# Two of x's loads on ScalarE's queue, and the feed-forward weights loaded behind W_q

**Profiler page.** One profiled execution on the slowest core, in us unless ns is written; L12 is line 12 of the kernel. 1 busy time (PEld: TensorE's weight loads), 2 busy tenths in 40 slices (PEclk: granted clock), 3 DMA queues, 4 the chain that ended last, 5 costly groups with the idle time before them and its releaser, 6 DMA issues.

```text
span 253.9 us, 6568 instructions; the slowest of 8 cores (249.0 to 253.9 us)
## 1 busy us (share of the span) xinstructions
PE 233.6 (92%) x2527; PEld 155.3 (61%) x2527; DVE 168.8 (66%) x444; ACT 135.2 (53%) x224; POOL 79.8 (31%) x105
## 2 busy tenths in 40 slices
PE   1999969999999999899879888999999999999995
PEld 1797548888749586545436554665555555566554
DVE  3741330378936799787798999979989978532223
ACT  4585220012485573853445554566776676757762
POOL 4003000000006074796998632363122221212210
PEclk9999997999999999999999999999999999999999
DMA  6999981000000271831732720300000000000002
GB/s 167 267 262 293 267 289 76 17 4 0 3 1 0 68 193 52 223 88 37 188 92 68 194 58 22 89 3 3 3 3 3 0 3 3 4 0 4 3 0 83
DMA packets 21136, 19.87 MB, mean 78 GB/s; under 512 B 8050, under 2 KB 20082, under 8 KB 20978
## 3 DMA queue, kind: packets, MB, share of 16 engines
q1 hardware_dynamic: 21070, 19.45, 27.7%
q10 hardware_dynamic: 36, 0.00, 0.0%
HBM read 10.37 MB, written 0.52 MB: 43 GB/s over the span
## 4 chain that ended last, share of the span: by engine, by line
PE 53%; DVE 20%; SPq 10%; DMA 8%; ACT 5%; issue 3%; DVEq 0%; ACTq 0%
PE ps L969 12%; PE ps L1109 11%; PE ps L1052 10%; PE ps L1125 9%; DVE pm L803 7%; DMA region_k<-in_wq_a 6%; SPq L323 4%; PE ps L1186 3%; DVE region_p L768 3%; PE ps L948 2%; DVE ps L800 2%; PE ps L1025 2%; DVE region_p L780 1%; PE ps L1031 1%; DVE region_p L776 1%
## 5 line engine op out<-in xcount | busy, mean ns | idle before, releaser
L665 ACT ACTIVATE region_p<-ps 128x1024 f32<-128x1024 f32 (+3 forms) x96 | 69.1, 772 | 41.4 <-PE ps L1109 41.4
L803 DVE TENSOR_REDUCE pm<-ps 128x1 f32<-128x512 f32 (+2 forms) x116 | 71.1, 649 | 9.4 <-PE ps L1052 7.0
L1052 PE MATMUL ps<-region_k,qst 96*32 96x512 bf16 (+3 forms) x640 | 49.0, 353 | 6.3 <-DVE pm L803 3.4
L465 POOL TENSOR_TENSOR region_p<-region_p,seen 128x128 int32<-128x128 int32 x64 | 28.5, 455 | 74.7 <-ACT region_p L665 74.6
L1109 PE MATMUL ps<-qst,region_k 98*128 98x256 bf16 (+7 forms) x384 | 38.5, 242 | 0.9 <-ACT region_p L665 0.4
L1125 PE MATMUL ps<-region_p,vu 128*17 128x256 f32 (+7 forms) x768 | 38.3, 317 | 0.0
L1109 PEld LDWEIGHTS ps<-qst,region_k 98*128 98x128 bf16 x384 | 29.3, 97 | 13.2 <-ACT region_p L665 5.3
L1052 PEld LDWEIGHTS ps<-region_k,qst 96*32 96x32 bf16 x640 | 13.9, 94 | 25.7 <-DVE pm L803 12.3
L1125 PEld LDWEIGHTS ps<-region_p,vu 128*17 128x17 f32 x768 | 19.9, 97 | 15.5 <-issue 1.8
L800 DVE CUSTOM_DVE_ANT_0 ps<-ps,masks 128x128 f32<-128x128 f32 (+3 forms) x44 | 21.5, 495 | 3.6 <-PE ps L1052 3.1
L418 POOL TENSOR_TENSOR region_p<-region_p,region_r 128x1024 f32<-128x1024 f32 x4 | 9.5, 2366 | 41.7 <-ACT region_p L530 41.7
(11 more groups left out here) (133 smaller groups left out, 290.8 us busy)
## 6 DMA issues: line engine op xcount, KB each, us to landing
region_k<-hml SPq DMA_DIRECT2D x24, 256.0 KB, 3.2
region_r<-in_rope SPq DMA_DIRECT2D x1, 2048.0 KB, 19.7
x<-in_x SPq DMA_DIRECT2D x3, 512.0 KB, 8.5
qst<-hml SPq DMA_DIRECT2D x24, 64.0 KB, 2.8
region_k<-in_wvT_a SPq DMA_DIRECT2D x1, 1024.0 KB, 14.1
region_k<-in_wkT_a SPq DMA_DIRECT2D x1, 1024.0 KB, 15.2
region_k<-in_woT_a SPq DMA_DIRECT2D x1, 1024.0 KB, 17.7
region_k<-in_wq_a SPq DMA_DIRECT2D x4, 256.0 KB, 11.4
```

What stands on the lines that cost most here:

```text
L465: pool.tensor_tensor(tile, tile, seen[:, :].unsqueeze(1).to_broadcast([P, HG, OT]), ALU.mult).then_inc(hid_ok, 1)
L665: act.activation(prob[:, s % SLOTS_P, :, off:], ps[:, bank:bank + 2, :].rearrange("p b (h t) -> p (b h) t", t=QB)[:, :, off:], ACT.Exp, sc ...
L803: dve.tensor_reduce(to, bank[:, 0:keys], AX.X, ALU.max).then_inc(mx_done, 1)
L1052: last = pe.matmul(ps[h * COLS:(h + 1) * COLS, bank, 0:keys], qst[0:KROWS, u * HG + h, (j * GT + a) * OT:(j * GT + a + 1) * OT], kst[0:KRO ...
```

**Old kernel.**

- time of the kernel before, lowest of three runs: 253.63 us
- the same, median and highest: 274.86 and 275.01 us
- span of the profiled execution, slowest core (core 3): 253.9 us
- its other cores: 249.0 to 253.1 us
- mean granted TensorE clock, core 3, core 0, all others: 0.993, 0.980, 1.000
- TensorE busy in core 3's span: 233.6 us (92%)
- VectorE, ScalarE, GpSimd busy: 168.8, 135.2, 79.8 us
- DMA rate, page's slices 2 to 6 (about 6 to 38 us): 262 to 293 GB/s

**Reference program.**

```python
x = x + attn_a(layernorm(x), W_q, W_k, W_v, W_o)   # linear attention, 16 heads of 64
x = x + ffn(layernorm(x), weight, disha)
x = x + attn_b(layernorm(x), ...)                  # causal softmax attention, 16 heads of 16
x = x + ffn(layernorm(x), weight, disha)
# attn_a: k, v, q = x @ W.T by heads; kv = einsum(k, v) over the sequence
#         out = (q @ kv) / 8, heads joined, @ W_o.T
# ffn:    x @ weight.T + (x as 4 pieces of 64 columns, summed) @ disha     disha is 64 x 256
```

**Change tried.** ScalarE issues the loads of x's groups 1 and 3 at the start of its program; SyncE keeps the rest. The loads of `ffn_wT` and `disha` move from ahead of W_o to behind W_q, and of disha only the first 128 rows are loaded, which GpSimd adds to both halves. The mean matmul moves behind M, into another PSUM bank, and the subtraction on VectorE behind the copy of M's second half; the first feed-forward layer waits for it.

```diff
-    dsh = chain_part(KC * D).rearrange("p (c d) -> p c d", c=KC)
+    dsh = chain_part(D)
...
-        for g in range(1, GROUPS):
-            sp.dma_start(x[:, g * GT:(g + 1) * GT, :], x_dram[:, g * GT:(g + 1) * GT, :]).then_inc(x_in[g], 16)
+        sp.dma_start(x[:, 2 * GT:3 * GT, :], x_dram[:, 2 * GT:3 * GT, :]).then_inc(x_in[2], 16)
         sp.dma_start(wvT_a, io["wvT_a"].rearrange("(c p) n -> p c n", p=P)).then_inc(wv_in, 16)
         sp.dma_start(wkT_a, io["wkT_a"].rearrange("(c p) n -> p c n", p=P)).then_inc(wk_in, 16)
-        sp.dma_start(weff[:, :, :], io["ffn_wT"].rearrange("(c p) n -> p c n", p=P)).then_inc(ffn_in, 16)
-        sp.dma_start(dsh, io["disha"].rearrange("(c p) n -> p c n", p=P)).then_inc(ffn_in, 16)
         sp.dma_start(woT_a, io["woT_a"].rearrange("(c p) n -> p c n", p=P)).then_inc(wo_in, 16)
         wq_heads = io["wq_a"].rearrange("(i k q) n -> k q i n", k=4, q=DKA)
         for i, heads in enumerate(((0, 2), (3, 1))):
             for half, head in enumerate(heads):
                 sp.dma_start(wq_a[half * DKA:(half + 1) * DKA, 4 * i:4 * i + 4, :], wq_heads[head]).then_inc(wq_in, 16)
+        sp.dma_start(weff[:, :, :], io["ffn_wT"].rearrange("(c p) n -> p c n", p=P)).then_inc(ffn_in, 16)
+        sp.dma_start(dsh, io["disha"][0:P, :]).then_inc(ffn_in, 16)
...
-        pool.tensor_tensor(weff[:, :, :], weff[:, :, :], dsh, ALU.add).then_inc(weff_ok, 1)
+        pool.tensor_tensor(weff[:, :, :], weff[:, :, :], dsh.unsqueeze(1).to_broadcast([P, KC, D]), ALU.add).then_inc(weff_ok, 1)
...
+        x_dram = io["x"].rearrange("(t p) d -> p t d", p=P)
+        for g in (1, 3):
+            act.dma_start(x[:, g * GT:(g + 1) * GT, :], x_dram[:, g * GT:(g + 1) * GT, :]).then_inc(x_in[g], 16)
         act.wait_ge(const_ok, 3)
...
-        dve.wait_ge(mean_ok, 1)
-        dve.tensor_tensor(weff[:, :, :], weff[:, :, :], ps[:, KB, 0:D].unsqueeze(1).to_broadcast([P, KC, D]),
-                          ALU.subtract).then_inc(weffc_ok, 1)
...
         dve.tensor_scalar(m_sb[:, 1, :], ps[:, KB + 1, 0:D], DKA ** -0.5, None, ALU.mult).then_inc(m_dve, 1)
+        dve.wait_ge(mean_ok, 1)
+        dve.tensor_tensor(weff[:, :, :], weff[:, :, :], ps[:, MB, 0:D].unsqueeze(1).to_broadcast([P, KC, D]),
+                          ALU.subtract).then_inc(weffc_ok, 1)
...
-        pe.wait_ge(wsum_ok, 1)
-        pe.wait_ge(const_ok, 4)
-        pe.matmul(ps[:, KB, 0:D], mean_w, w_sum, start=True, stop=True).then_inc(mean_ok, 1)
         pe.wait_ge(wk_in, 16)
...
         pe.wait_ge(wq_in, 16 * 4)
-        pe.wait_ge(weffc_ok, 1)
...
             last.then_inc(m_ok, 1)
+        pe.wait_ge(wsum_ok, 1)
+        pe.wait_ge(const_ok, 4)
+        pe.matmul(ps[:, MB, 0:D], mean_w, w_sum, start=True, stop=True).then_inc(mean_ok, 1)
...
         turn_second(1)
+        pe.wait_ge(weffc_ok, 1)
         ffn(0)
```

**After the run.** Run time went up by 1.7%.

The changed kernel took 258.4 us in the median of four runs (257.24 to 259.15). Its ratio to the kernel before is 1.0166, interval 1.0102 to 1.0231: slower beyond the uncertainty of the measurement, though not clearly by 2%.

A forecast was written before the change was run, and what follows sets the result against it. Core 3 (253.9 us) was bound by M's wait for W_q, core 5 by TensorE's work after group 0. Core 3 gains 3.6 us, to about 250.3, but core 0 ends at about 254; forecast 253.0 us, range 249.5 to 256.0.

The forecast's parts named there:

- the size of group 0's delay: Start of x's loading: ScalarE's 1 MB beside group 0 lands its second half about 1 us later, ending gapless cores 1 us later.
- The unlikely branch: Group 0 delayed by 3 us and a core again losing clock, ending at 259 us; slower by over 2% had 0.07.
- W_q's wait: Before M on core 3: 512 KB less ahead of W_q, M about 1.9 us earlier, clock kept 1.7 more, 3.6 us together.
- The moved feed-forward work: Behind W_q and M: GpSimd's additions (1.27 us) and VectorE's subtraction (0.68 us) have time; mean matmul adds about 0.2 us.
- Which core sets the end: Core 0, at 253.1 us without a gap before M, goes to about 254 us and covers core 3's gain.
- The base: Starting spans before the change: core 3 slowest at 253.9 us, core 0 at 253.1, core 5 at 251.2.

**Why the prediction was wrong.**

The forecast was no change, 253.0 us with a range of 249.5 to 256.0; the kernel took 258.4 us and is slower by 1.7%.

**The main cause.** ScalarE's two loads put 1 MB of x ahead of and beside group 0, the first four tiles, whose second half landed 7.8 to 9.8 us after its issue instead of 3.7 to 5.3. TensorE has no gap between that half group and the end of M on any core of the changed kernel, so the delay went through to the end. With this split alone the kernel took 258.96 us, ratio 1.023; with all of x on SyncE's queue again and the weights still moved it took 253.56 us, ratio 0.9999. The core spans at a mean clock of at least 0.999 had medians of 254.3 and 249.1 us in the two, against 249.5 us in the kernel before and 253.9 us with the whole change.

**The step that failed: the size of group 0's delay.** The forecast named this mechanism, and that the cores without a gap would end later by as much, but put it at "about 1 us later", without a row for it. It was 3.4 us on core 5 (8.53 against 5.14 us) and 2.5 to 5.6 us over the eight cores. The rate in the table of the kernel before would have given more: 1 MB at 262 to 293 GB/s are 3.6 to 4.0 us of all 16 engines, and an even division of the engines until group 0's 512 KB are through costs about half of that. Not even the even division held: from 2 to 8 us ScalarE's queue moved 1.04 MB on core 5, SyncE's 0.66 MB. ScalarE's loads were issued at 0.76 and 1.26 us, ahead of the half group at 1.65 us, and on every core of every kernel profiled x's loads landed in the order of their issue over both queues. So the term to use was the full 1 MB, 3.6 to 4.0 us. The order is read from the traces; what in the chip makes it was not tested.

**The unlikely branch came true.** The forecast also named, as the way to the other side, group 0 delayed by 3 us and a core losing clock again, with the end at 259 us. That is about what the profile shows: 2.5 us and more of delay, and core 2 at 257.2 us with a mean clock of 0.987. Core 2 lost its clock between 100 and 150 us (0.94 there), far behind M.

**W_q's wait: gone as forecast, but not by the bytes alone.** The forecast had core 3's wait of 2.44 us before M shrink to about 0.5 us, because W_q's last piece would land 1.9 us earlier. After the change no core waits for W_q, M runs in 7.10 us instead of 8.86 on core 3, and the granted clock there stays at 1.000. But the last piece landed 8.0 us earlier on core 3, at 28.7 us (issued at 17.8, landed 10.9 us later) instead of 36.7 us. With the split alone, where the feed-forward weights still stand ahead of W_q, it landed at 29.7 to 31.4 us on the eight cores. In the profile before it landed at 30.0 to 32.5 us on five cores and at 35.6 to 36.7 us on cores 3, 4 and 6, and no core of the five other profiles comes near that. The bytes ahead of W_q are the same in these two kernels, so they alone don't explain the wait that the forecast wanted to save. The kernel before was traced once only; what made the three late there stays open. Core 3's span is 254.0 us, not the 250.3 forecast, because of group 0; with the weights moved alone it needed 249.4 us.

**The moved feed-forward work: right that it has room, its price too high.** It was to add 0.2 us. On core 5 it adds 0.08 us behind M, where it partly covers the copy of M's second half, and takes 0.43 us away ahead of KV, the product that comes before M. The net gain with the weights moved alone was 0.4 us on cores at full clock, and none that the time shows.

**Which core sets the end: right in part.** The forecast had core 3's gain covered by core 0, at about 254 us with its lower clock. Core 0 needed 253.7 us, but by luck: its M ended 3.3 us later than before (44.97 against 41.67 us), and its mean clock was 1.000 and no longer 0.980. The slowest core of the profile is core 2.

**The base: two errors that nearly cancel.** The forecast summed core spans and gave the sum as the time. In every run that has both, the time is 1.75 to 1.85 us above the slowest core's span (258.98 against 257.2 us in the profiled one), so even a right sum would have read 1.8 us low. By this the profiled execution of before, with a span of 253.9 us, can't be the one of 253.63 us; it took about 255.7 us, an estimate. It was an unusually long one: in the 13 later runs of the kernel before, the slowest core needed 249.9 to 253.6 us, 251.6 in the median. The base of 253.9 us was so 2.3 us too high as a span and close to the median time of 253.44 us by luck.

**What to carry to other kernels.**

When transfers are limited by the engines and not by their issue, a second queue brings no bandwidth for the first data: it lets later data in ahead of what the first compute step waits for. Price such a move by all bytes that are now issued before the critical transfer, on either queue, divided by the measured rate, and follow the delay down the chain of the cores that have no gap. A queue used late is no remedy: 512 KB that ScalarE issued when SyncE had already issued some 4 MB took 16.4 us.

**What the runs showed of the hardware that was not expected.**

ScalarE's queue took 61% of the bytes between 2 and 8 us on core 5 when both queues were filled from the start (1.04 of 1.71 MB; on core 2 it was 1.00 of 1.42 MB), yet only 12% from 6 to 22 us on core 2 when its one load was issued after some 4 MB of SyncE's (0.52 of 4.36 MB). The Trainium skill, "DMA: Bandwidth & Descriptors", section "Queues, rings and completion order", has each DMA engine go round-robin between the queues that have work, packet by packet. No even alternation shows in either count (1049 packets against 685, and 528 against 2289); whether each queue always had work to offer, the traces don't show. What both shares fit is the order of issue: on all 48 cores of the six profiles x's loads landed in the order in which they were issued, over both queues. For the 1 MB weights the order is looser: the late 512 KB landed at 22.05 us, ahead of W_o, which was issued 0.9 us before them and landed at 25.8 us.

The granted clock fell on single cores at places that no change had touched. In the changed kernel's profile it was core 2; windows of core 2, and then of core 5, columns as busy time (instructions) by engine, granted clock, DMA share and GB/s:

```profile
100.00:150.00 50.00, 45.57 (x532) 24.31 (x534) 40.31 (x107) 26.75 (x42) 38.65 (x30) 0.94 0.51 126
150.00:200.00 50.00, 48.33 (x815) 28.66 (x811) 45.86 (x111) 30.28 (x46) 16.00 (x32) 1.00 0.07 16
```

```profile
100.00:150.00 50.00, 44.94 (x590) 24.65 (x588) 42.46 (x113) 27.42 (x44) 40.31 (x33) 1.00 0.47 122
```

From M's end to the end of the span core 2 needs 210.7 us (257.2 less 46.51) and core 5, with 1.000 throughout, 208.7 us (254.3 less 45.59): the dip cost about 2.0 us. A mean clock below 0.999 on at least one core stands in 35 of the 41 runs of the six kernels that list every core. With it the slowest core's time of the unchanged kernel varied from 251.75 to 255.37 us over 13 runs, so a gain well below 2 us can't be read from the time of a few runs.
